# One register load per expert on SyncE, and three experts' data loaded in the attention before them

### Which function is being tuned?

```python
x = x + xattn0(layernorm(x), ctx, ctx)          # 16 heads, softmax
# mixture of experts
xn = layernorm(x).reshape(-1, 256)
scores = softmax(xn @ gate_w.T)
topk_w, topk_ids = top_k(scores, 8)
topk_w = topk_w / (topk_w.sum(-1, keepdims=True) + 1e-20)
g = xn[t] @ w_gate[e].T; u = xn[t] @ w_up[e].T  # for each token t of each expert e
out = (silu(g) * u) @ w_down[e].T
x = x + (sum over the 8 experts of topk_w * out)
x = x + xattn1(layernorm(x), ctx, ctx)          # causal, with projections
x = x + blocks_ffn(layernorm(x))                # 4 of 16 blocks per token
```

### What does the change do?

The start of each tile and the expert's number stand in one table, `orders`, and one load without bounds checks reads an expert's entries into SyncE's registers; DVE's load of the expert's number is unchecked too. Each tile still has its own row transfer. Weights have four buffers in place of three; weights and rows now lie in tiles that outlive the attention, whose query stacks and split parts share their space. SyncE loads the weights of the first three experts after the second batch of keys, and their rows as the last thing of the attention, after the scatters have landed. The tables of starts, valid rows and spare places are made with fewer, wider operations on DVE from numbers that GpSimd prepares; keys 3 and on are projected ahead of the second transposition of tables, and two more batches of keys are split ahead of the table of the rest.

```diff
+GROUPS_OF_KINDS = [(4, slice(0, 4)), (3, slice(4, 32)), (2, slice(32, EXPERTS))]
+WIDEST = 1
+SPANS = {t: [(a, min(WIDEST, t - a)) for a in range(0, t, WIDEST)] for t in sorted(set(RANK_TILES))}
+ZONE = P * WIDEST
+AHEAD = 3
+BOUNDED = "the tables hold indices of experts and rows of lists by construction"
...
+ROWS_RING, WEIGHTS_RING = 3, 4
+HALF = FF - P
...
     def sync_last(self, sp):
-        for b in range(BATCH):
+        k = self.k
+        for b in range(2):
+            self.write_keys(sp, b)
+        sp.wait_ge(self.orders_ready, 1)
+        sp.wait_ge(self.blank_half, 1)
+        for q in range(AHEAD):
+            expert, *_ = load_order(self.nc, sp, k, q)
+            load_gu(sp, k, expert, q, k.gu_in[q])
+            load_down(sp, k, expert, q, k.down_in[q])
+        for b in range(2, BATCH):
             self.write_keys(sp, b)
         for j in range(KEYS):
             sp.wait_ge(self.keys_out[j], 32 * BATCH // KEYS)
+        for done, count in self.attention_done:
+            sp.wait_ge(done, count)
         sp.wait_ge(self.blanked, 16 * 8)
+        for r in range(ROUTE_RING):
+            sp.wait_ge(self.scattered[r], 16 * 2 * TOP_K * len(range(r, BATCH, ROUTE_RING)))
+        for q in range(AHEAD):
+            _, *begins = load_order(self.nc, sp, k, q)
+            load_rows(sp, k, q, begins)
...
+        nc.gpsimd.memset(k.w_down[0:P - HALF, :, 1, :], 0.0).then_inc(self.blank_half, 1)
...
-        for j in range(MOST):
-            then(nc.vector.tensor_scalar(tiles, picked, float(-P * j), 0.0, ALU.add, ALU.max))
-            then(nc.vector.scalar_tensor_tensor(k.begins[:, :, j], key[0:1], float(LIST), tiles[0:1], ALU.mult, ALU.add))
-            then(nc.vector.tensor_scalar(k.valid[:, :, j], tiles, self.line[:, 1:2], -1.0, ALU.is_ge, ALU.mult))
-            then(nc.vector.scalar_tensor_tensor(k.spare[:, :, j], tiles, self.line[:, 1:2], self.spare_i[:, :, j], ALU.is_lt, ALU.mult))
+        then(nc.vector.tensor_copy(key[0:1], k.orders[:, :, 0]))
+        dve.wait_ge(self.lines_ready, 1)
+        then(nc.vector.tensor_tensor(self.starts[:], picked.unsqueeze(2).to_broadcast([P, E, MOST]), self.below[:], ALU.subtract))
+        then(nc.vector.tensor_scalar(self.starts[:], self.starts[:], 0.0, None, ALU.max))
+        nc.vector.scalar_tensor_tensor(k.orders[:, :, 1:1 + MOST // WIDEST], key[0:1].unsqueeze(2).to_broadcast([1, E, MOST // WIDEST]), float(LIST),
+                                       self.starts[0:1, :, 0:MOST:WIDEST], ALU.mult, ALU.add).then_inc(self.orders_ready, 1)
         self.rest_keys(dve, 2)
+        then(nc.vector.tensor_tensor(self.outside[:], self.starts[:], self.lines[:], ALU.is_lt))
+        then(nc.vector.tensor_scalar(k.valid[:], self.outside[:], -1.0, None, ALU.add))
+        then(nc.vector.tensor_tensor(k.spare[:], self.outside[:], self.spare_i[:], ALU.mult))
+        for b in range(2, 4):
+            self.rest_keys(dve, b + 1)
+            self.low_keys(dve, b)
...
-        self.project_keys(pe, 3)
+        for b in range(3, BATCH):
+            self.project_keys(pe, b)
         pe.wait_ge(self.rest_ready, 1)
         pe.matmul(self.ps[:, 0:2 * P], self.ones_f[:], self.diagonal[:].rearrange("p a n -> p (a n)"), start=True, stop=True).then_inc(self.turned, 1)
-        for b in range(4, BATCH):
-            self.project_keys(pe, b)
...
+def load_order(nc, sp, k, q):
+
+    spans = SPANS[KIND_TILES[q]]
+    _, values = nc.values_load_multi_w_load_instructions(k.orders[0:1, q, 0:1 + len(spans)], [mybir.EngineType.SP])
+    expert = nc.s_assert_within(values[0], 0, EXPERTS - 1, skip_runtime_bounds_check_because=BOUNDED)
+    return expert, *(nc.s_assert_within(begin, 0, EXPERTS * LIST - P * width, skip_runtime_bounds_check_because=BOUNDED)
+                     for begin, (_, width) in zip(values[1:], spans))
+
+
+def load_rows(sp, k, q, begins):
+
+    for begin, (at, width) in zip(begins, SPANS[KIND_TILES[q]]):
+        sp.dma_start(k.rows[:, q % ROWS_RING, at:at + width].rearrange("p t w -> p (t w)"),
+                     k.sorted[bass.ds(begin, P * width)].rearrange("(p t) w -> p (t w)", p=P)).then_inc(k.lists_in[q % ROWS_RING], 16)
+
+
+def load_gu(sp, k, expert, slot, done):
+    sp.dma_start(k.w_gu[:, slot], k.dram["w_gu"][bass.ds(expert, 1)].rearrange("e p c n -> (e p) c n")).then_inc(done, 16)
+
+
+def load_down(sp, k, expert, slot, done):
+    w = k.dram["w_down"][bass.ds(expert, 1)].rearrange("e p c n -> (e p) c n")
+    sp.dma_start(k.w_down[0:FH, slot, 0], w[:, 0]).then_inc(done, 16)
+    sp.dma_start(k.w_down[FH:P, slot, 0], w[0:P - FH, 1]).then_inc(done, 16)
+    sp.dma_start(k.w_down[P - HALF:P, slot, 1], w[P - FH:FH, 1]).then_inc(done, 16)
+
...
-        R, WR, RR = 8, 3, 3
+        R, WR, RR = 8, WEIGHTS_RING, ROWS_RING
...
-                def load_rows(q):
-                    wait(sp, turned, PIECE[max(q - RR + 1, 0)])
-                    wait(sp, taken, q - RR + 1)
-                    wait(sp, marks, q - RR + 1)
-                    for j in range(KIND_TILES[q]):
-                        begin = sp.value_load(k.begins[0:1, q, j:j + 1], min_val=0, max_val=EXPERTS * LIST - P)
-                        sp.dma_start(rows[:, q % RR, j], k.sorted[bass.ds(begin, P)]).then_inc(rows_in[q % RR], 16)
-
                 before = None
-                for q in range(KINDS + 1):
+                for q in range(AHEAD, KINDS + 1):
                     if q < KINDS:
-                        expert = sp.value_load(k.kinds[0:1, q:q + 1], min_val=0, max_val=EXPERTS - 1)
-                        load_rows(q)
+                        expert, *begins = load_order(nc, sp, k, q)
+                        sp.wait_ge(turned, PIECE[q - RR + 1])
+                        sp.wait_ge(marks, q - RR + 1)
+                        load_rows(sp, k, q, begins)
                         wait(sp, gu_cut, 2 * (q - WR + 1))
-                        load_gu(sp, expert, q % WR, gu_in[q % WR])
-                    if q == 0:
-                        sp.wait_ge(cleared, 2)
-                    else:
+                        load_gu(sp, k, expert, q % WR, gu_in[q % WR])
+                    if q > AHEAD:
                         wait(sp, down_cut, q - WR)
-                        load_down(sp, before, (q - 1) % WR, down_in[(q - 1) % WR])
+                        load_down(sp, k, before, (q - 1) % WR, down_in[(q - 1) % WR])
                     before = expert
                 for j in range(R):
                     sp.wait_ge(placed[j], 16 * len(range(j, STATIC, R)))
...
-                    expert = dve.value_load(k.kinds[0:1, q:q + 1], min_val=0, max_val=EXPERTS - 1)
+                    _, (expert,) = nc.values_load_multi_w_load_instructions(k.orders[0:1, q, 0:1], [mybir.EngineType.DVE])
+                    expert = nc.s_assert_within(expert, 0, EXPERTS - 1, skip_runtime_bounds_check_because=BOUNDED)
...
+        k.rows = early.enter_context(nc.sbuf_tensor("rows", [P, ROWS_RING, MOST, ROW], F32))
+        k.w_gu = early.enter_context(nc.sbuf_tensor("w_gu", [P, WEIGHTS_RING, DC, 2 * FF], F32))
+        k.w_down = early.enter_context(nc.sbuf_tensor("w_down", [P, WEIGHTS_RING, 2, D], F32))
...
-            k.qst0 = first.enter_context(nc.sbuf_tensor("a0_qst", [ROWS + MROWS, 4, HSTEP, SEQ], BF16))
-            k.split_parts = first.enter_context(nc.sbuf_tensor("split_parts", [P, 2, 2, 3, DC * SEQ], BF16))
+            k.qst0 = k.rows[0:ROWS + MROWS].rearrange("p r t w -> p (r t w)")[:, 0:2 * HSTEP * SEQ].bitcast(BF16).rearrange(
+                "p (u h n) -> p u h n", u=4, h=HSTEP)
+            k.split_parts = k.w_gu[:].rearrange("p r c n -> p (r c n)").bitcast(BF16).rearrange(
+                "p (u k a n) -> p u k a n", u=2, k=2, a=3)
...
+                early.close()
```

More of the change, by code:

```diff
@@ L705, in open @@
         self.spare_i = sb("spare_i", [P, E, MOST], I32)
+        self.line_no = sb("line_no", [P, E, MOST], I32)
+        self.below = sb("below", [P, E, MOST], F32)
+        self.lines = sb("lines", [P, E, MOST], F32)
+        self.starts = sb("starts", [P, E, MOST], F32)
+        self.outside = sb("outside", [P, E, MOST], F32)
         self.reset = sb("reset", [P, 2, E], F32)
@@ L753, in open @@
         self.kinds_ready, self.rest_ready = sem("kinds_ready"), sem("rest_ready")
+        self.orders_ready, self.lined, self.lines_ready = sem("orders_ready"), sem("lined"), sem("lines_ready")
+        self.blank_half = sem("blank_half")
         self.wk = sb("wk", [P, DC, DC, P], F32)
@@ L877, in gpsimd @@
         nc.gpsimd.memset(self.reset[:, 1, 0:1], 0.0).then_inc(self.converted, 1)
+        nc.gpsimd.memset(k.w_down[0:P - HALF, :, 1, :], 0.0).then_inc(self.blank_half, 1)
+        nc.gpsimd.memset(self.below[:], 0.0).then_inc(self.lined, 1)
+        nc.gpsimd.memset(self.line_no[:], 0).then_inc(self.lined, 1)
+        pool.wait_ge(self.lined, 2)
+        spans = [(kinds, at, width) for tiles, kinds in GROUPS_OF_KINDS for at, width in SPANS[tiles]]
+        for kinds, at, width in spans:
```

(59 more changed lines are left out.)

### What did one profiled run look like?

One profiled execution on the slowest core, in us unless ns is written; L12 is line 12 of the kernel. 1 busy time (PEld: TensorE's weight loads), 2 busy tenths in 40 slices (PEclk: granted clock), 3 DMA queues, 4 the chain that ended last, 5 costly groups with the idle time before them and its releaser, 6 DMA issues. The chain is left out here.

```text
span 1035.4 us, 21260 instructions
## 1 busy us (share of the span) xinstructions
PE 822.8 (79%) x6402; PEld 675.4 (65%) x6421; DVE 724.5 (70%) x2031; ACT 596.9 (58%) x1279; POOL 385.1 (37%) x367
## 2 busy tenths in 40 slices
PE   1167788876548999999998888871688899889998
PEld 1124555444437999988898777861467677668887
DVE  5767788876526787777788888865587876746533
ACT  3435565653226787777787777761155556654343
POOL 4510377677721454444453334340353330021100
PEclk9999888888878999999999999995599999989999
DMA  7799786634666877778787777756778754200001
GB/s 229 203 261 267 243 276 227 202 131 154 218 194 185 244 239 232 231 234 233 236 252 234 220 227 233 229 174 264 211 215 230 221 122 119 87 5 21 1 21 42
DMA packets 112965, 195.90 MB, mean 189 GB/s; under 512 B 18368, under 2 KB 83264, under 8 KB 110544
## 3 DMA queue, kind: packets, MB, share of 16 engines
q1 hardware_dynamic: 96784, 149.93, 50.1%
q0 software_dynamic: 16064, 44.58, 11.6%
HBM read 121.30 MB, written 72.88 MB: 188 GB/s over the span
## 5 line engine op out<-in xcount | busy, mean ns | idle before, releaser
L1321 POOL DMA_INDIRECT expert_outs<-ex_result,ex_places x164 | 166.2, 1013 | 229.8 <-ACT ex_result L1469 197.5
L633 ACT ACTIVATE a_probs<-a_ps 128x512 f32<-128x512 f32 (+1 forms) x256 | 133.0, 539 | 83.1 <-PE a_ps L493 45.6
L892 POOL DMA_INDIRECT expert_rows<-rt_rows,rt_idx x128 | 125.1, 978 | 105.9 <-DVE rt_rows L992 68.4
L1367 PE MATMUL ex_ps<-ex_x_high,ex_gu_high 128*128 128x256 f32 (+2 forms) x384 | 133.0, 346 | 23.1 <-DVE ex_x_low L1529 22.4
L476 PE MATMUL a_ps<-stacked_keys,a_qst 96*128 96x256 bf16 (+1 forms) x512 | 110.8, 288 | 36.6 <-DMA stacked_keys<-k_stack 11.6
L1369 PE MATMUL ex_ps<-ex_x_high,ex_gu_low 128*128 128x256 f32 (+2 forms) x384 | 121.8, 317 | 0.0
L1368 PE MATMUL ex_ps<-ex_x_low,ex_gu_high 128*128 128x256 f32 (+2 forms) x384 | 121.7, 317 | 0.0
L493 PE MATMUL a_ps<-a_qst,stacked_keys 98*128 98x256 bf16 (+1 forms) x512 | 105.0, 276 | 6.2 <-ACT a_probs L633 3.3
L574 DVE TENSOR_REDUCE a_negmax<-a_ps 128x2 f32<-128x512 f32 x128 | 84.7, 685 | 28.8 <-PE a_ps L476 28.2
L571 DVE TENSOR_REDUCE a_blockmax<-a_ps 128x3 f32<-128x384 f32 x128 | 69.9, 552 | 41.0 <-PE a_ps L479 39.6
L1383 PE MATMUL ex_ps<-ex_down_high,ex_hidden_high 128*128 128x256 f32 x328 | 93.2, 284 | 2.3 <-ACT ex_result L1469 2.2
(11 more groups left out here) (311 smaller groups left out, 2141.8 us busy)
## 6 DMA issues: line engine op xcount, KB each, us to landing
ex_rows<-expert_rows SPq DMA_DIRECT2D x164, 176.0 KB
ex_w_gu<-in_w_gu_dram SPq DMA_DIRECT2D x64, 384.0 KB
gathered<-expert_outs SPq DMA_DIRECT2D x16, 1024.0 KB, 5.8
expert_rows<-rt_blank SPq DMA_DIRECT2D x8, 1408.0 KB
a_qst<-q_stack SPq DMA_DIRECT2D x32, 192.0 KB, 4.5
stacked_keys<-k_stack SPq DMA_DIRECT2D x32, 192.0 KB, 4.4
ex_w_down<-in_w_down_dram SPq DMA_DIRECT2D x64, 96.0 KB
a_qst<-q_stack SPq DMA_DIRECT2D x32, 128.0 KB, 4.3
```

Source lines behind the costliest of these rows:

```text
L633: nc.scalar.activation(probs[:, s, 0:cols], ps[:, 2 + s % 2, 0:cols], ACT.Exp, scale=scale).then_inc(exped, 1)
L892: nc.gpsimd.indirect_dma_start(k.sorted, bass.IndirectOffsetOnAxis(ap=self.idx[:, 2 * m + j, s:s + 1], axis=0), self.rows[:, m % ROUTE_RIN ...
L1321: nc.gpsimd.indirect_dma_start(k.outs, bass.IndirectOffsetOnAxis(ap=places[:, t:t + 1], axis=0), result[:, t % R], None).then_inc(placed[t ...
L1367: pe.matmul(bank, high, x_high[:, u, c, 0:tokens], start=(c == 0), stop=False)
```

### What were the times without the change?

| | |
|---|---|
| runs | 1042.72 us median, 1036.45 to 1045.15 |
| profiled execution | 1037.43 us, span 1035.4 us |
| mean granted clock of PE | 0.932 |
| PE busy | 822.8 us (79%) |
| DVE busy | 724.5 us (70%) |
| ACT busy | 596.9 us (58%) |
| POOL busy | 385.1 us (37%) |
| data moved | 195.90 MB, mean 189 GB/s |
| expert row transfers | 164 of 176 KB |
| weights of gate and up | 64 of 384 KB |

### What did the forecast say?

With two tiles SyncE's queue was taken as the bound, with three PE as nearly full. Savings of 14 (two tiles), 6 (three tiles), 4 and 2 (front) sum to 26 us: 1042.7 - 26 = 1017 us, range 1001 to 1033.

### Did it help?

Faster: a run takes 3.6% less time than it did.

The changed kernel takes 1002.24 us (median of 4 runs, 1000.29 to 1006.82) against 1039.74 us for the kernel before in the same comparison: a ratio of 0.9641, with a 95% interval of 0.9581 to 0.9701. The profiled execution took 1006.82 us, its span is 1005.0 us.

The account below looks back on a forecast made before the run.

Parts of the forecast that it names:

- Main cause: Experts with two tiles: SyncE's queue is full at 5.2 us per expert; one unchecked load replacing the checked ones relieves it.
- Two tiles: Stage of 32 experts with two tiles: pace becomes 4.75 us per expert, 31 times 0.45, 14 us saved.
- SyncE's need: Two tiles: four times 0.51 us, two more times 0.51 us and about 1 us for the load, some 4.1 us.
- the allowance for imperfect overlap: Two tiles: DVE and PE need 4.2 us each per expert; with imperfect overlap 4.75 us was taken.
- Three tiles: Stage with three tiles, about 185 us: PE nearly full (37.80 of 40 us), idle share 10 us, 6 taken back.
- The front: Before the experts' stage: 4 us from PE's wait for the table going, 2 us net from early transfers.
- The first term: Front: PE's 11.15 us wait behind the table goes, as key projections stand ahead; DVE's table work remains; 4 us.
- The second term: Front: weights arrive early, but twelve row transfers, about 9 us, must issue before the phase closes; 2 us net gain.
- The fear that denser transfers would stretch the landings: Experts' stage: weights and rows land later, pace stays; with the front losing, about 1053 us; slower was given 0.04.

### Why was the prediction right, and where its sizes missed?

The forecast was 1017 us, 26 us saved of 1042.7, with a range of 1001 to 1033. The result is 1002.24 us, 37.5 us under the 1039.74 us of the same comparison. The direction and the mechanism held and the stage sizes were off in both directions. The time lies only 1.2 us inside the range, and that is luck in part: by the stages, the experts with two and three tiles won 32.2 us where 20 were forecast, and the front with the first four experts 2.5 where 6 were.

- **Main cause, right.** The forecast said that SyncE's queue sets the pace of the experts with two tiles, and that one unchecked load in place of the checked ones relieves it. Shown both ways: the kernel before with SyncE's loads alone made single and unchecked took 1002.31 us (ratio 0.9671), as fast as the whole change (0.9641) within the intervals; the changed kernel with separate, checked loads on SyncE took 1026.44 us (0.9895). In the latter, an expert with two tiles takes 5.25 us again, and 4.65 us in every run without the checks on SyncE. The other parts of the change are thus worth some 10 us while SyncE is slow, and nothing that can be told once it is fast.
- **What in the loads, more precisely.** The forecast took the merged, unchecked load as one thing. With the loads separate but unchecked the kernel took 1002.02 us, as with one load. A load in front of a row costs SyncE about 0.3 us and its checks another 0.3 us; without the checks the queue needs 4.34 us per expert (4.14 with one load), already below the 4.65 us that an expert then takes. So taking out the checks is what pays, and merging the loads is slack. What sets those 4.65 us stays open: PE, DVE and ScalarE are each busy 34 to 37 of 40 us there, and none is full.
- **Two tiles, mis-sized.** 14 us were forecast, 31 experts times 0.45 us, from a pace of 4.75 us. It became 4.65 us from 5.26 (162.94 us over 31), so 18.8 us. The estimates of SyncE's need (4.1 us, measured 4.14) and of PE's and DVE's (4.2 us each; by their busy shares 4.3 and 4.2 after) were fair; the pace before was taken as 5.2 and the allowance for imperfect overlap was 0.1 us too large, which together make the 0.61 us per expert that were won.
- **Three tiles, the largest miss.** The forecast took PE as the limit there, read its busy share of 37.80 in 40 us as 10 us of idle time in the stage, and took 6 of them. The stage went from 183.95 to 170.51 us, 13.4 us, more than the idle time that was read. SyncE's queue was the limit here too: before, it issued one expert's transfers in 6.57 us, the pace of the stage, and waited only 1.4 us in all while the 64 experts ran, while PE, once it is not held up, takes an expert every 5.96 us. With the loads on SyncE alone changed the stage took 170.52 us, the whole of the gain. The idle time was also read too small, since busy time overstates how much PE was used: over 340 to 500 us its busy time rose by 3% (154.47 to 159.85), its matmul records by 7% (1048 to 1125) and its weight loads' busy time by 7% (147.16 to 157.48), and the stage became 7% shorter. The Trainium skill, Perfetto Trace Analysis, section "Identifying the Most-Contended Engine", says that the matmuls' busy share is a poor measure of headroom and that the busy share of the weight loads, with the share of peak arithmetic, should be used; this trace agrees for the weight loads, by the numbers just given.
- **The front, wrong.** 6 us were forecast, 4 from the earlier projections and 2 from the early transfers. The front won 1.5 us and the first four experts 1.0. Three things are added up in these 1.5 us. With the loads on SyncE alone changed the first expert is taken at 307.51 us instead of 310.52; about 1.7 of these 3.0 us are the loads', which the forecast had not counted here, and the rest is scatter. The first term was real and too small: PE's wait of 11.15 us behind the table is gone, and with all transfers in the experts' phase the reordering brings the first expert from 307.51 to 301.17 us, 6.3 us. The second term had the wrong sign: with the early transfers the first expert is taken at 308.99 us, a loss of 7.8. The forecast had the twelve row transfers about right (9 us, measured 8.24), but it put at nothing that the early weights stand in the queue ahead of stores of keys, for which the barrier waits: the last store is issued at 292.26 us instead of 282.69. By an estimate from the traces that delay is nearly the whole loss; early rows without early weights were not run. These starts are from one execution of each kernel, and in five kernels with the early transfers they lie between 305.99 and 308.99 us. In the whole time the loss is not told apart from zero (996.91 us without the early transfers, ratio 0.9577, interval 0.9512 to 0.9642).
- **Rivals that fell.** With SyncE's loads fast, a fourth weight buffer is worth nothing (1000.97 us with three), nor is DVE's unchecked load (1000.64 us with a checked one). The fear that denser transfers would stretch the landings and hold the pace did not come true: the DMA share rose from 0.76 to 0.85 with two tiles, at 266 GB/s, and an expert took 4.65 us instead of 5.26.

### What carries over to other kernels?

Count what a queue does between transfers, not only the transfers: where one queue issues many transfers at addresses read from a table, every register load and every bounds check in front of it adds to the period. The sign of it is a queue that issues at a steady spacing and hardly waits (1.4 us over 64 experts here), even where an arithmetic engine looks nearly full by its busy time. Take the checks out first, where the values are bounded by construction, and stop when the queue's period is under that of the engines. Before moving transfers ahead of a barrier, look at what the issuing queue has there that the barrier waits for; here it had key stores, and the first expert came 7.8 us later for it. A deeper ring of weights and an earlier start bought nothing once the queue was fast.

### What did the runs show of the hardware?

- On SyncE a register load in front of a row transfer took about 0.3 us and its checks about 0.3 us (two row transfers span 0.89, 1.19 and 1.47 us without either, with the load, and with both), against 0.51 us from the start of one weight transfer to the next. One load of three values in place of three loads shortened an expert in the queue by only 0.20 us (4.34 to 4.14).
- A transfer's issue is not a fixed cost. In the changed kernel the stores of keys and values held SyncE 0.36 to 0.6 us each from 262 to 280 us, and 1.05 to 1.38 us each between 280.5 and 293.6 us; in the slice of 280 to 300 us the DMA share was 0.90 at 301 GB/s.
- PE's busy time of 94 to 97% in the slices from 380 to 540 us of the kernel before hid a stage that could still get 7% shorter (183.95 to 170.51 us) at the same granted clock of 1.00.
- The three-tile stage takes 170.51 to 170.53 us in all six runs without checked loads on SyncE: once PE is full, neither buffers nor tables nor the start of the stage move it.
